# Query-input normalisation of a three-stage token kernel moved from VectorE to ScalarE, with one more GpSimd product

## The chip, the cores and the metric

The kernel runs on the 8 cores of one Trainium2 chip. Each core takes one sequence of 4096 tokens by 1024 features; nothing passes between the cores. The time is that of the device, in microseconds, of the slowest core. The engines of a core are TensorE (PE; its weight loads are shown as PEld), VectorE (DVE), ScalarE (ACT), GpSimd (POOL) and SyncE (SP), each with a queue that it works through in the written order.

## The reference

```python
def _layernorm(x, axis=-1, eps=1e-5):
    m = jnp.mean(x, axis=axis, keepdims=True)
    v = jnp.var(x, axis=axis, keepdims=True)
    return (x - m) / jnp.sqrt(v + eps)

x = x + 0.5 * ffn(_layernorm(x))     # ffn: real(ifft(fft(x) @ w)) + bias
x = x + attn(_layernorm(x))          # q = x @ wq; k = v = x; tril(q k) v, no softmax, 16 heads of 64
x = x + 0.5 * ffn(_layernorm(x))
```

x is (8, 4096, 1024) in fp32. The feed-forward part is linear, so that its Fourier transforms and its complex weight come down to one real 1024 by 1024 matrix. The attention is linear too, with a causal mask.

## The kernel before, in words

**Set-up.** About the first 150 us build the folded feed-forward matrix and the query matrix, each as a pair of fp16 planes (wMX, wMY and wQX, wQY), and write them to SBUF. **Loop.** The 4096 tokens are 32 groups of 128, taken two at a time: 16 pairs P. In pair P the code names six groups: a and b are those of the pair before, a1 (even) and b1 (odd) the pair's own, a2 and b2 the next pair's. For each group there are three stages, k = 1 (first feed-forward), 2 (attention) and 3 (second feed-forward). In pair P, TensorE does stage 3 of a and b, stage 2 of a1 and b1 and stage 1 of a2 and b2. There is no planner; the order of each engine's work is written out by hand (lines 518 to 598 for TensorE, 748 to 774 for ScalarE, 1004 to 1072 for VectorE, 337 to 355 for GpSimd), and the engines are held together by semaphores that count groups.

**One normalised input, stage 2.** VectorE adds the first feed-forward's result to the residual tile R and leaves the row sums in mv (L832, semaphore m_e[1]). ScalarE makes the negative mean (L669) and the sum of squares about it (L675, m_mv). GpSimd adds the epsilon (L304) and raises to the power -0.5 (L307, m_rs), both on one column. VectorE then writes n2 = (R + negative mean) * rstd (`ve_norm`, L797, m_n[2]). TensorE transposes n2 into the PSUM tile ps_T (L362). ScalarE evicts ps_T as the upper fp16 plane qU (L620), and splits n2 itself as vU (L624); VectorE makes the lower planes qV (L808) and vV (L821). TensorE also takes n2 for the attention's state (L426).

**What is shared.** All transposes and all attention scores go through one PSUM tile, ps_T. Before TensorE writes the next transpose into it, `pe_t_read` waits for both planes of the one before: pU of ScalarE (L631) and pV of VectorE (L813). GpSimd adds the output bias to R (`gp_bias`, L312), and may do so only when R has been normalised. The stores of a group wait for its stage-3 sum on VectorE (L836).

**Where the normalisations of stage 2 stand.** Even groups: at the end of a pair, on VectorE between its parts of the attention of b1 (`ve_state(b1)`, then the normalisation of a2, then `ve_att(b1, 1)`). On ScalarE the last of the pair are the variances of a1 and a2, the eviction `sc_round(3, a1)` and the variance of b1. TensorE transposes stage 3 of a1, does two quarters of a feed-forward, and transposes n2 of a2. Odd groups: in the first third of a pair, on VectorE after the statistics of a2. Group 0 is done ahead of the loop. The loop therefore has 15 even and 16 odd normalisations of stage 2, and there is one ahead of it.

Of the kernel before, what the change touches and what calls it, by code (L numbers as in the profile page):

```python
# [7 lines left out]
F32 = mybir.dt.float32  # L8
# [3 lines left out]
AF = mybir.ActivationFunctionType  # L12
ALU = mybir.AluOpType
# [13 lines left out]
NSLOT = 6  # L27
# [10 lines left out]
def build_program():  # L38
    nc = bass.Bass("TRN2", target_bir_lowering=False)
# [13 lines left out]
    with contextlib.ExitStack() as S0:  # L53
        E0 = S0.enter_context
# [86 lines left out]
        rstd = {k: [E0(nc.sbuf_tensor("rstd%d%d" % (k, j), [128, 2], F32)) for j in range(2)]  # L141
# [152 lines left out]
        def gp_rstd(gp, k, g):  # L294
            gp.wait_ge(m_mv[k], g + 1)
            if g >= 2:

                gp.wait_ge(m_n[k], g - 1)
            r2 = rstd[k][g % 2]
            if k == 1:  # L300
                gp.tensor_scalar(r2[:, 0:1], mv[k][g % 2][:, 1:2], EPS, None,
                                 op0=ALU.add).then_inc(m_ve[k], 1)
            else:
                gp.tensor_scalar(r2[:, 0:1], mv[k][g % 2][:, 3:4], 1.0 / D, EPS,  # L304
                                 op0=ALU.mult, op1=ALU.add).then_inc(m_ve[k], 1)
            gp.wait_ge(m_ve[k], g + 1)
            gp.tensor_tensor(r2[:, 1:2], r2[:, 0:1], sexp[:, 0:1], op=ALU.pow).then_inc(m_rs[k], 1)  # L307

# [299 lines left out]
        def sc_round(se, k, g):  # L608
            se.wait_ge(m_t[k], g + 1)
            if k == 2:  # L610
# [11 lines left out]
                if g >= 2:  # L622
                    se.wait_ge(m_o, 2 * (g - 1))
                se.activation(vU[g % 2][:, :], n2[g % 2][:, :], AF.Copy,  # L624
# [38 lines left out]
        def sc_var(se, k, g):  # L663
# [6 lines left out]
            else:  # L670
# [5 lines left out]
                          accum_out=m[:, 3:4]).then_inc(m_mv[k], 1)  # L676

        @block.scalar
        def _(se):
# [67 lines left out]
            sc_var(se, 2, 0)  # L747
            for P in range(NP):
# [4 lines left out]
                if P:  # L753
                    sc_round(se, 3, b)
                sc_round(se, 2, b1)
# [14 lines left out]
                if more:  # L770
                    sc_state(se, b1)
                    sc_var(se, 2, a2)
                sc_round(se, 3, a1)
# [43 lines left out]
        def ve_value(ve, g):  # L817
            ve.wait_ge(m_vu, g + 1)
# [67 lines left out]
        def _(ve):  # L886
# [116 lines left out]
            ve_norm(ve, 2, 0, n2[0])  # L1003
            for P in range(NP):
# [10 lines left out]
                if P:  # L1015
                    ve.wait_ge(m_st, b)
                ve_norm(ve, 2, b1, n2[1])
# [46 lines left out]
                if more:  # L1064
                    ve_state(ve, b1)
                    ve.wait_ge(m_st, a1 + 1)
                    ve_norm(ve, 2, a2, n2[0])
# [62 lines left out]
```

## Time and profile before

| what | us |
|---|---|
| three runs | 1065.6, 1076.58, 1208.93 |
| their median | 1076.58 |
| the profiled execution, whole | 1064.14 |
| its span on the slowest core (core 6) | 1062.6 |
| spans of all cores | 1056.9 to 1062.6 |

One execution was profiled; the durations and instants used below are those of its slowest core. The span runs from the first to the last instruction. The 1.5 us between span and time lie around it. The mean granted TensorE clock is 0.973 on that core, and 1.00 within the loop.

### The profile page before, as it was taken

The numbers are of one execution on the slowest core, as the hardware profiler recorded it, in microseconds if no ns is written. First come the engines' busy times: TensorE is split into PE (matmuls) and PEld (weight loads), VectorE is DVE, ScalarE is ACT, GpSimd is POOL, SyncE is SP. The second block draws the span as 40 slices with busy tenths as digits, with TensorE's granted clock in tenths as the row PEclk, the third lists the DMA queues.
The fourth block names the chain that finished last, engine by engine and source line by source line (L and its number), as shares of the span: only waits on it lengthen the run. The fifth ranks groups of instructions, "written<-read, shape, count | busy, mean of one in ns | idle before, by whom it ended". The sixth has DMA issues, their size and how long they took to land.

```text
span 1062.6 us, 23033 instructions; the slowest of 8 cores (1056.9 to 1062.6 us)
## 1 busy us (share of the span) xinstructions
PE 966.7 (91%) x8660; PEld 656.5 (62%) x8660; DVE 730.6 (69%) x901; ACT 417.6 (39%) x621; POOL 238.6 (22%) x280
## 2 busy tenths in 40 slices
PE   0379558999999999999999999999999999999887
PEld 0367427576766667675757576767676666667563
DVE  4876775867676767767586757586767677777562
ACT  1445532524343434344352524352534243434331
POOL 0001232231313130403131323222131313040211
PEclk9989788999999999999999999999999999999998
DMA  7722320020202010101111010202020202010000
GB/s 237 201 81 80 99 80 2 2 80 2 80 2 81 2 60 22 60 22 40 42 34 48 20 62 1 80 2 80 2 80 2 80 2 80 2 41 2 21 21 40
DMA packets 14843, 52.46 MB, mean 49 GB/s; under 512 B 1552, under 2 KB 1808, under 8 KB 14736
## 3 DMA queue, kind: packets, MB, share of 16 engines
q1 hardware_dynamic: 14736, 50.99, 14.5%
q8 instruction: 72, 1.18, 0.4%
q14 instruction: 35, 0.29, 0.1%
HBM read 34.21 MB, written 16.78 MB: 48 GB/s over the span
## 4 chain that ended last, share of the span: by engine, by line
PE 83%; DVE 7%; ACT 4%; issue 3%; DMA 1%; POOL 1%; SPq 0%; DVEq 0%; ACTq 0%; POOLq 0%
PE ps_A L382 40%; PE ps_A L394 11%; PE ps_A L397 10%; PE ps_T L362 8%; PE ps_T L413 3%; PE ps_B L443 3%; PE ps_S L426 3%; PE ps_B L454 3%; DMA wst<-wib 1%; PE ps_all L473 1%; PE ps_all L475 1%; ACT wQX L744 1%; ACT wMX L735 1%; DVE wQY L998 1%; ACT sqj L675 0%
## 5 line engine op out<-in xcount | busy, mean ns | idle before, releaser
L382 PE MATMUL ps_A<-wMX,pU 128*128 128x512 f16 x1024 | 241.0, 384 | 2.6 <-ACT pU L631 2.6
L382 PE MATMUL ps_A<-wMY,pV 128*128 128x512 f16 x1024 | 236.7, 379 | 0.0
L382 PEld LDWEIGHTS ps_A<-wMX,pU 128*128 128x128 f16 x1024 | 97.6, 99 | 111.6 <-issue 8.6
L382 PEld LDWEIGHTS ps_A<-wMY,pV 128*128 128x128 f16 x1024 | 97.8, 98 | 105.1
L312 POOL TENSOR_TENSOR R<-R,sbias 128x1024 f32<-128x1024 f32 x64 | 150.9, 2370 | 42.0 <-DVE nA L793 21.7
L649 ACT ACTIVATE sX<-sM 128x1024 f16<-128x1024 f32 x64 | 67.6, 1057 | 190.5 <-DVE sM L853 139.4
L841 DVE SCALAR_TENSOR_TENSOR qY<-ps_A,qX 128x512 f16<-128x512 f32 x64 | 44.3, 692 | 137.2 <-ACT qX L640 137.2
L394 PE MATMUL ps_A<-qU,wQX 128*128 128x256 f16 x1024 | 134.8, 275 | 2.8 <-DVE qV L808 2.8
L397 PE MATMUL ps_A<-qV,wQY 128*128 128x256 f16 x1024 | 134.4, 275 | 0.0
L304 POOL TENSOR_SCALAR rstd<-mv 128x1 f32<-128x1 f32 x64 | 12.2, 191 | 532.7 <-ACT sqj L675 532.7
L394 PEld LDWEIGHTS ps_A<-qU,wQX 128*128 128x128 f16 x1024 | 98.4, 99 | 20.9 <-issue 3.0
L397 PEld LDWEIGHTS ps_A<-qV,wQY 128*128 128x128 f16 x1024 | 101.0, 99 | 12.4
L631 ACT ACTIVATE pU<-ps_T 128x1024 f16<-128x1024 f32 x64 | 65.5, 1024 | 103.6 <-PE ps_T L362 103.6
L813 DVE SCALAR_TENSOR_TENSOR pV<-pU,ps_T 128x1024 f16<-128x1024 f16 x64 | 78.2, 1221 | 29.1 <-ACT pU L631 29.1
L640 ACT ACTIVATE qX<-ps_A 128x512 f16<-128x512 f32 x64 | 37.6, 588 | 132.9 <-PE ps_A L397 132.9
L853 DVE TENSOR_TENSOR sM<-ps_T,smask 128x1024 f32<-128x1024 f32 x64 | 78.0, 1219 | 16.3 <-PE ps_T L413 16.1
L362 PE MATMUL ps_T<-sid,nA 128*128 128x128 f32 x512 | 69.6, 281 | 13.7 <-DVE pV L813 11.0
L862 DVE SCALAR_TENSOR_TENSOR sY<-sM,sX 128x1024 f16<-128x1024 f32 x64 | 78.0, 1219 | 4.8 <-ACT sX L649 4.8
L675 ACT ACTIVATE sqj<-R,mv 128x1024 f32<-128x1024 f32 x64 | 73.5, 1149 | 5.9
L473 PE MATMUL ps_all<-tU,gX 128*128 128x512 f32 x64 | 27.7, 433 | 49.6 <-DVE gY L941 43.1
L362 PEld LDWEIGHTS ps_T<-sid,nA 128*128 128x128 f32 x512 | 60.3, 145 | 20.2 <-issue 14.3
L620 ACT ACTIVATE qU<-ps_T 128x1024 f16<-128x1024 f32 x32 | 32.8, 1024 | 86.8 <-PE ps_T L362 86.8
(103 smaller groups left out, 1373.7 us busy)
## 6 DMA issues: line engine op xcount, KB each, us to landing
R<-x SPq DMA_DIRECT2D x32, 512.0 KB, 4.1
out<-R SPq DMA_DIRECT2D x32, 512.0 KB, 2.6
wqA<-wq SPq DMA_DIRECT2D x8, 512.0 KB, 6.6
tst<-tab SPq DMA_DIRECT2D x2, 1024.0 KB, 8.6
wst<-wra SPq DMA_DIRECT2D x4, 512.0 KB, 7.7
wst<-wrb SPq DMA_DIRECT2D x4, 512.0 KB, 8.9
wst<-wia SPq DMA_DIRECT2D x4, 512.0 KB, 10.4
wst<-wib SPq DMA_DIRECT2D x4, 512.0 KB, 11.5
```

The lines of the kernel that those rows point to most:

```text
L312: gp.tensor_tensor(r[:, :], r[:, :], sbias[:, :], op=ALU.add).then_inc(m_b[k], 1)
L362: last = pe.matmul(ps_T[:, 128 * i:128 * (i + 1)], src[:, 128 * i:128 * (i + 1)], sid[:, :], is_transpose=True, start=(i % 4 == 0), stop=( ...
L382: last = pe.matmul(ps_A[a][:, 512 * h:512 * (h + 1)], plane[:, 128 * kb:128 * (kb + 1)], w[:, 1024 * kb + 512 * h:1024 * kb + 512 * (h + 1 ...
L394: pe.matmul(slot, tile128(wQX, kb, ob), qU[:, 256 * kb:256 * (kb + 1)], start=(kb == 0), stop=False)
L397: last = pe.matmul(slot, tile128(wQY, kb, ob), qV[:, 256 * kb:256 * (kb + 1)], start=False, stop=(kb == 7))
L631: se.activation(pU[i % 3][:, :], ps_T[:, :], AF.Copy, scale=1.0 / SPH).then_inc(m_pu[k], 1)
L649: se.activation(sX[g % 2][:, 1024 * w:1024 * (w + 1)], sM[n % 2][:, :], AF.Copy, scale=SPH - 1.0).then_inc(m_ax, 1)
L675: se.activation(sqj[:, :], R[g % NSLOT][:, :], AF.Square, bias=m[:, 2:3], accum_out=m[:, 3:4]).then_inc(m_mv[k], 1)
L813: ve.scalar_tensor_tensor(pV[i][:, :], pU[i][:, :], 1.0 - SPH, ps_T[:, :], op0=ALU.mult, op1=ALU.add).then_inc(m_pv[k], 1)
L841: ve.scalar_tensor_tensor(qY[:, 512 * b:512 * (b + 1)], ps_A[b // 2][:, 512 * (b % 2):512 * (b % 2 + 1)], QK * SPH, qX[:, 512 * b:512 * (b ...
L853: ve.tensor_tensor(sM[n % 2][:, :].rearrange("p (h q) -> p h q", q=128), src[:, :].rearrange("p (h q) -> p h q", q=128), smask[:, :].unsqu ...
L862: ve.scalar_tensor_tensor(sY[g % 2][:, 1024 * w:1024 * (w + 1)], sM[n % 2][:, :], SPH, sX[g % 2][:, 1024 * w:1024 * (w + 1)], op0=ALU.mult ...
```

## The change

Normalising stage 2 moves from VectorE to ScalarE: n2 = rstd * R + (rstd * negative mean), as one Identity activation with both the scale and the bias read from a column of the small tile rstd. The bias is made by one more GpSimd product on one column, behind the power, which itself it waits for. The semaphore m_rs[2] now counts two for each group. The small tiles rstd have four columns instead of two. On VectorE the 32 calls are taken out with the waits ahead of them. On ScalarE `sc_norm2` stands: after the variance of group 0 ahead of the loop; for odd groups after `sc_round(3, b)` and ahead of `sc_round(2, b1)`; for even groups after the variance of a2 and ahead of `sc_round(3, a1)`.

```diff
@@ -138,7 +138,7 @@
                 for k in (1, 2, 3)}
         mv = {k: [E0(nc.sbuf_tensor("mv%d%d" % (k, j), [128, 4], F32)) for j in range(2)]
               for k in (1, 2, 3)}
-        rstd = {k: [E0(nc.sbuf_tensor("rstd%d%d" % (k, j), [128, 2], F32)) for j in range(2)]
+        rstd = {k: [E0(nc.sbuf_tensor("rstd%d%d" % (k, j), [128, 4], F32)) for j in range(2)]
                 for k in (1, 2, 3)}
 
         with contextlib.ExitStack() as S1:
@@ -305,6 +305,10 @@
                                  op0=ALU.mult, op1=ALU.add).then_inc(m_ve[k], 1)
             gp.wait_ge(m_ve[k], g + 1)
             gp.tensor_tensor(r2[:, 1:2], r2[:, 0:1], sexp[:, 0:1], op=ALU.pow).then_inc(m_rs[k], 1)
+            if k == 2:
+                gp.wait_ge(m_rs[2], 2 * g + 1)
+                gp.tensor_tensor(r2[:, 2:3], r2[:, 1:2], mv[2][g % 2][:, 2:3],
+                                 op=ALU.mult).then_inc(m_rs[2], 1)
 
         def gp_bias(gp, k, g):
             r = R[g % NSLOT]
@@ -621,6 +625,7 @@
                               scale=1.0 / SPH).then_inc(m_pu[2], 1)
                 if g >= 2:
                     se.wait_ge(m_o, 2 * (g - 1))
+                se.wait_ge(m_n[2], g + 1)
                 se.activation(vU[g % 2][:, :], n2[g % 2][:, :], AF.Copy,
                               scale=1.0 / SPH).then_inc(m_vu, 1)
                 return
@@ -674,6 +679,16 @@
             se.wait_ge(m_mu[k], g + 1)
             se.activation(sqj[:, :], R[g % NSLOT][:, :], AF.Square, bias=m[:, 2:3],
                           accum_out=m[:, 3:4]).then_inc(m_mv[k], 1)
+
+        def sc_norm2(se, g):
+            se.wait_ge(m_rs[2], 2 * g + 2)
+            r2 = rstd[2][g % 2]
+            if g >= 2:
+                se.wait_ge(m_t[2], g - 1)
+                se.wait_ge(m_st, g - 1)
+                se.wait_ge(m_vv, g - 1)
+            se.activation(n2[g % 2][:, :], R[g % NSLOT][:, :], AF.Identity, bias=r2[:, 2:3],
+                          scale=r2[:, 1:2]).then_inc(m_n[2], 1)
 
         @block.scalar
         def _(se):
@@ -745,6 +760,7 @@
                               AF.Copy, scale=sc_(1, 2)).then_inc(m_qx, 1)
             se.wait_ge(m_sz, 4)
             sc_var(se, 2, 0)
+            sc_norm2(se, 0)
             for P in range(NP):
                 a, b, a1, b1, a2, b2 = [2 * P - 2 + i for i in range(6)]
                 more = P < NP - 1
@@ -752,6 +768,7 @@
                 sc_var(se, 2, b1)
                 if P:
                     sc_round(se, 3, b)
+                sc_norm2(se, b1)
                 sc_round(se, 2, b1)
                 if more:
                     sc_round(se, 1, a2)
@@ -770,6 +787,7 @@
                 if more:
                     sc_state(se, b1)
                     sc_var(se, 2, a2)
+                    sc_norm2(se, a2)
                 sc_round(se, 3, a1)
                 sc_var(se, 3, b1)
             sc_round(se, 3, NG - 1)
@@ -815,6 +833,7 @@
                                     op1=ALU.add).then_inc(m_pv[k], 1)
 
         def ve_value(ve, g):
+            ve.wait_ge(m_n[2], g + 1)
             ve.wait_ge(m_vu, g + 1)
             if g >= 2:
                 ve.wait_ge(m_o, 2 * (g - 1))
@@ -1000,7 +1019,6 @@
                                         op0=ALU.mult, op1=ALU.subtract).then_inc(m_qy, 1)
             ve.wait_ge(m_dsm, 32)
             ve_ffn(ve, 1, 0, 0)
-            ve_norm(ve, 2, 0, n2[0])
             for P in range(NP):
                 a, b, a1, b1, a2, b2 = [2 * P - 2 + i for i in range(6)]
                 more = P < NP - 1
@@ -1012,9 +1030,6 @@
                 ve_value(ve, a1)
                 if more:
                     ve_stats(ve, a2)
-                if P:
-                    ve.wait_ge(m_st, b)
-                ve_norm(ve, 2, b1, n2[1])
                 if P:
                     ve_rest(ve, 3, b)
                     ve_ffn(ve, 3, a, 0)
@@ -1063,8 +1078,6 @@
                 ve_att(ve, b1, 0)
                 if more:
                     ve_state(ve, b1)
-                    ve.wait_ge(m_st, a1 + 1)
-                    ve_norm(ve, 2, a2, n2[0])
                 ve_att(ve, b1, 1)
                 ve_rest(ve, 3, a1)
                 if more:
```

## Rows read from the trace of the kernel before

**Rows 1.** The page: busy us (share of the span) of each engine, xinstructions.

```profile
PE 966.7 (91%) x8660; PEld 656.5 (62%) x8660; DVE 730.6 (69%) x901; ACT 417.6 (39%) x621; POOL 238.6 (22%) x280
```

**Rows 2.** TensorE waits, 182 to 1000 us: who for whom, us, times, longest.

```profile
PE ps_B L443 <- issue: 2.3, 13, 0.2
PE ps_B L443 <- DVE R L881: 0.9, 2, 0.5
PE ps_T L413 <- DVE qY L841: 0.2, 1, 0.2
PE ps_B L454 <- DVE sY L862: 0.2, 1, 0.2
```

**Rows 3.** Stretch in mid-loop: us, busy us by engine (count), clock, DMA, GB/s.

```profile
539.00:595.00 56.00, 55.83 (x530) 37.50 (x529) 39.64 (x51) 22.56 (x35) 14.26 (x17) 1.00 0.11 39
```

**Rows 4.** Timeline at a pair's end, even group: start us, us, instruction, [idle].

```profile
535.39 0.19 POOL L304 TENSOR_SCALAR rstd<-mv 128x1 f32<-128x1 f32 x1 [2.18 <-ACT sqj L675]
...
535.73 0.55 POOL L307 TENSOR_TENSOR rstd<-rstd,sexp 128x1 f32<-128x1 f32 x1
...
536.39 0.81 DVE L797 TENSOR_SCALAR n<-R,mv,rstd 128x1024 f32<-128x1024 f32 x1 [0.28 <-POOL rstd L307]
...
537.28 1.02 ACT L631 ACTIVATE pU<-ps_T 128x1024 f16<-128x1024 f32 x1 [2.11 <-PE ps_T L362]
537.41 2.36 POOL L312 TENSOR_TENSOR R<-R,sbias 128x1024 f32<-128x1024 f32 x1 [1.13 <-DVE n L797]
...
538.41 1.22 DVE L813 SCALAR_TENSOR_TENSOR pV<-pU,ps_T 128x1024 f16<-128x1024 f16 x1 [0.42 <-ACT pU L631]
...
540.42 1.04 PE L362 MATMUL ps_T<-sid,n 128*128 128x128 f32 x8
...
541.67 1.02 ACT L620 ACTIVATE qU<-ps_T 128x1024 f16<-128x1024 f32 x1 [1.84 <-PE ps_T L362]
542.59 1.05 ACT L624 ACTIVATE vU<-n 128x1024 f16<-128x1024 f32 x1
```

**Rows 5.** Timeline in a pair's first third, odd group.

```profile
547.40 0.55 POOL L307 TENSOR_TENSOR rstd<-rstd,sexp 128x1 f32<-128x1 f32 x1
...
547.66 1.02 ACT L631 ACTIVATE pU<-ps_T 128x1024 f16<-128x1024 f32 x1 [0.82 <-PE ps_T L362]
...
550.80 1.04 PE L362 MATMUL ps_T<-sid,n 128*128 128x128 f32 x8
```

**Rows 6.** Timeline of the start of the loop, groups 0 and 1.

```profile
150.62 0.57 POOL L307 TENSOR_TENSOR rstd<-rstd,sexp 128x1 f32<-128x1 f32 x1
151.30 0.81 DVE L797 TENSOR_SCALAR n<-R,mv,rstd 128x1024 f32<-128x1024 f32 x1 [5.40 <-POOL rstd L307]
...
152.26 1.94 PE L362 MATMUL ps_T<-sid,n 128*128 128x128 f32 x8 [7.88 <-DVE n L797]
...
158.24 0.55 POOL L307 TENSOR_TENSOR rstd<-rstd,sexp 128x1 f32<-128x1 f32 x1
...
159.31 0.81 DVE L797 TENSOR_SCALAR n<-R,mv,rstd 128x1024 f32<-128x1024 f32 x1
...
160.27 1.94 PE L362 MATMUL ps_T<-sid,n 128*128 128x128 f32 x8 [6.07 <-DVE n L797]
...
163.49 1.22 DVE L808 SCALAR_TENSOR_TENSOR qV<-qU,ps_T 128x1024 f16<-128x1024 f16 x1 [1.65 <-ACT qU L620]
...
164.97 0.45 PE L362 MATMUL ps_T<-sid,nA 128*128 128x128 f32 x1 [2.75 <-DVE qV L808]
```

**Rows 7.** Groups of instructions: line, operation, shapes xcount, busy us, mean ns.

```profile
L624 ACT ACTIVATE vU<-n 128x1024 f16<-128x1024 f32 x32 | 33.5, 1048 | 0.0
...
L744 ACT ACTIVATE wQX<-wqB,scal 128x1024 f16<-128x1024 f32 x4 | 4.3, 1136 | 0.0
...
L680 ACT ACT_TABLE_LOAD x1 | 1.3, 1283 | 1.1 <-PEq L39 1.1
```

## The prediction

> **What bounds the kernel now.** I read the page's busy times first. TensorE is busy for 966.7 of 1062.6 us, VectorE for 730.6 [rows 1]. That is a mean over a set-up, a loop of 16 pairs of token groups and a tail, so the stages come next. In a 56 us stretch in mid-loop, which is a hair more than one pair, TensorE is busy for 55.83 us at full granted clock, VectorE for 39.64, ScalarE for 22.56, GpSimd for 14.26 [rows 3]. The waits of TensorE over the steady part, 182 to 1000 us, are the third view: 2.3 + 0.9 + 0.2 + 0.2 = 3.6 us in 818 [rows 2]. In the loop TensorE is thus the bound, and an engine beside it matters only where it makes TensorE late. Moving work from VectorE (71% busy there) to ScalarE (40%) frees nothing that the end waits for. What is left to read is the distance between each moved result and TensorE's need for it, at the places where the query's input is normalised.
>
> **The change, part by part.** It removes 32 VectorE normalisations of 0.81 us, adds 32 GpSimd products on one column and 32 ScalarE activations, and moves the normalisation's place in three queues.
>
> Price of the activation. No row shows one with a scale and a bias read from tensors both. A plain copy takes 1048 ns, one with its scale from a tensor 1136 [rows 7], so a tensor operand adds 88 ns; with two of them I take 1136 + 88 = 1224 ns. From below it could cost 1136 (the second is free), from above 1400. The Trainium skill, "ScalarE: Activation LUTs", What ACT_TABLE_LOAD costs, gives 186 + 0.833 ns an element and about 93 ns for each pointer operand, by which it would be 1225 ns; no run here shows two pointers yet.
>
> Price of the product. The one-column operation without a power takes 0.19 us, the one with a power 0.55 [rows 4]. It is a multiplication, so I take 0.22 us, with 0.55 as the upper end. It must wait for the power in front of it, as the power waits for the addition in front of it: 535.39 + 0.19 to 535.73, a gap of 0.15 us [rows 4]. I take 0.15 again between GpSimd and ScalarE; VectorE follows GpSimd after 0.11 (535.73 + 0.55 to 536.39).
>
> The even group (loop's end, 15 times). Before, the power ends at 536.28 and VectorE has normalised by 537.20 [rows 4]. After: product 536.43 to 536.65, activation 536.80 to 538.02. TensorE needs this input at 540.42, so the result itself is in time. But the activation stands in ScalarE's queue, and behind it waits the eviction pU of the third stage, which starts at 537.28 now. Successive ScalarE operations overlap a little in the trace (qU runs from 541.67 to 542.69, vU behind it starts at 542.59 [rows 4]); with 0.09 of this pU starts at 538.02 - 0.09 = 537.93, 0.65 us later. VectorE's rest pV follows pU: from 538.41 to 539.06, so it ends at 540.28. TensorE's next transpose into the same PSUM tile waits for pV. Its distance from a late rest can be read in the start: qV ends at 164.71 and the transpose begins at 164.97, 0.26 us [rows 6]. So it can begin at 540.54, where it begins at 540.42 now: **0.12 us lost in each of 15 pairs, 1.8 us.** With a 1136 ns activation it is 0.03 us and with a 1400 ns activation and a 0.55 us product 0.63 us: 0.5 to 9.5 us in all.
>
> What else waits behind the activation there: the variance of the third stage's odd group, 0.65 us later, then its normalisation on VectorE, which has over 4 us until TensorE transposes it. In GpSimd's queue the bias addition of the third stage waits for the normalisation and starts at 538.2 instead of 537.41 [rows 4]; the next small operation behind it is held by the same late variance, so nothing more comes of it. VectorE's last attention residue of the pair, which stood behind the normalisation, can start earlier; nothing that TensorE waits for hangs on it.
>
> The odd group (first third of a pair). The power ends at 547.95, the product at 548.32. ScalarE has pU of the third stage in front, 547.66 to 548.68, so the activation runs from 548.59 to 549.81. The transpose is due at 550.80 [rows 5]: with 0.15 us on the way, 0.84 us of cover are left. Cost nothing, here 15 times (the last pair has the same distance); the cover goes if the activation or the power is that much later. GpSimd's bias addition moves by 1.0 us, and its reader, VectorE's sum of the second feed-forward, comes over 7 us later. The first-stage power on GpSimd moves by 0.4 us and is read 2 us later.
>
> The start. Here TensorE does wait for the normalised input, 7.88 and 6.07 us [rows 6], so every delay is paid. Group 0: the power ends at 151.19, product 151.34 to 151.56, activation 151.71 to 152.93, transpose at 153.08 instead of 152.26, **0.82 us**. Group 1 inherits it, since its variance stands behind the eviction of group 0 on ScalarE: power until 159.61, product 159.76 to 159.98, activation 160.13 to 161.35, transpose 161.50 instead of 160.27. VectorE gave away 0.52 us there before (158.79 to 159.31, it was at statistics), so the two cost 1.23 us together, not 1.64. The bounds are 0.8 and 2.6 us.
>
> The columns added to the six small tiles move all later tiles by 48 bytes in a partition. No row shows an effect of an address; I take none, and hold 1 us to either side for it. No DMA is moved, and stores follow the third stage's sums, which do not move.
>
> Sum: 1.8 + 1.2 = 3.0 us on the profiled execution's 1064.1, that is 1067.1. The lowest run shown, 1065.6, lies 1.5 above that execution, the median of the three, 1076.6, 12.4 above. One of the three is far off, so I go by the lowest: 1067.1 + 1.5 = 1068.6, say **1069 us**.
>
> **The rivals.** *Relief of VectorE pays.* VectorE is freed of 0.81 us twice a pair, and TensorE waits on it 3.2 us in the loop, the first two of [rows 2]. If all of that goes and the even group costs nothing, the time is 1064.1 + 1.2 - 3.2 = 1062.1, with the 1.5 about 1063.6. Against it: these waits come ahead of the moved operation in the queue, at a residue that does not stand behind a normalisation. It can't be more, as 3.6 us is all the waiting that there is.
>
> *ScalarE's chain is the bound at the pair's end.* Activation and product are at their upper ends: 9.5 + 2.6 us, so 1076.2, and 1077.7 with the 1.5. For it: the cover is thin, 540.42 less 539.63 for a delay of 0.65 and a way of 0.26. Against it: the power's price does not fit a product.
>
> *The activation changes tables (the slower side).* The new function is none of those that the kernel uses. If it is not in the loaded table, it needs one load ahead of it and one back for the copy behind it, of 1.28 us each; the trace shows a single load [rows 7]. At the pair's end the delay of pU becomes 0.65 + 2.57 = 3.22, the loss 0.12 + 2.57 = 2.69 us, 40 in 15 pairs; the odd group runs out of its 0.84 by 0.44 with the first load, 7 in all, and the start pays 4. That is 1064 + 3 + 51 = 1118, or 1099 where the first load hides in the wait for the power. It decides over 2% (21.3 us) from a delay of pU of about 1.9 us. The Trainium skill, "ScalarE: Activation LUTs", Table sets, says that cheap functions like identity and copy are in every set, by which no load comes; it also prices a switch at 2.66 us with its drain, and by that the two at the pair's end would cost 5.3 each time and the whole near 1150. The trace agrees as far as it goes: copies and squares live with one load.
>
> *It does not do what it says*: the normalisation's place costs nothing at all in the loop. Then 1065.3, or 1066.8 with the 1.5; this is inside the forecast.
>
> **How the numbers follow.** Forecast, with the free case in it, 0.76; relief 0.08; upper ends 0.11; table 0.03; 0.02 for something unseen. A change within 2% can't be told from none by a measurement of this kernel. Faster needs 21 us and no more than 3.6 are to be had: 0.01, out of the unseen. Slower by over 2%: the table's 0.03 and the other 0.01 of the unseen, 0.04. Same: 0.95. The range starts at the relief case less the address's 1 us, 1062, and reaches past the upper ends, 1077.7; as the median of runs lay as far as 11 us above the lowest, and that may come again on top of 3, it goes to 1080. The likeliest case by itself is 1066 to 1072.
>
> **What would show it.** In the changed profile: activations near 1.22 us and one table load; a product near 0.2 us; TensorE waiting at the query's even transpose for pV, 0.1 to 0.2 us a pair, in a new row of its waits; a period longer by the same; transposes of the start at 153.1 and 161.5; VectorE's busy time down by 26 us, ScalarE's up by 39, with the span not following either. It would be wrong if a second table load appears, if the odd group's transpose waits, or if the period falls below the old one.

## The result, and the profile after

The changed kernel is a little slower. Each was run 20 times; the ratio to the kernel before is 1.0045, with a 95% interval of 1.0028 to 1.0062; on the kernel before's median, 1065.3 us, that is 4.8 us. In some executions of either kernel a few cores have a mean granted clock of 0.96 or less and take at least 10 us longer, so the ratio leaves out such runs where they are clear (five of the changed kernel's 20, at 1130 to 1236 us), and means over cores below take only those at 0.970 or more. The medians of all 20 runs are 1072.8 and 1065.3 us, and the lowest runs 1067.4 and 1064.4. The 1076.6 us shown for the kernel before was the middle of three runs and lies 11 us above the median of twenty. The profiled execution took 1072.8 us, with a span of 1071.2.

The page of the changed kernel, its busy times (the same columns as in [rows 1]):

```profile
PE 970.5 (91%) x8660; PEld 656.1 (61%) x8660; DVE 706.0 (66%) x869; ACT 456.4 (43%) x653; POOL 241.1 (23%) x312
```

VectorE went down from 730.6 to 706.0 us, ScalarE up from 417.6 to 456.4, GpSimd from 238.6 to 241.1, and TensorE's busy time hardly moved. So far this is the forecast. There is one load of an activation table, as before.

TensorE's waits over the steady part, 182 to 1010 us (columns as in [rows 2], slowest core):

```profile
PE ps_B L447 <- DVE R L900: 2.2, 5, 0.5
PE ps_B L447 <- issue: 1.7, 10, 0.2
PE ps_T L366 <- issue: 0.8, 5, 0.2
PE ps_T L366 <- DVE pV L831: 0.2, 1, 0.2
```

The wait in front of the transpose (L366) is new, as expected, but its two rows add up to 1.0 us only, with 0.2 of it put down to pV, and the first row has grown. That isn't where the length of a pair is read: a matmul behind a short wait shows little idle time, since the one ahead of it is drawn up to its modelled end. The length of a pair is read from the spacing of the same instruction in two pairs. The even eviction qU comes every 55.88 us before and every 56.22 to 56.24 us after (the median of 14 spacings on each core), on all eight cores. The other stages are read in the same way. Evictions qU of groups 1, 3 and 31 on a core of both kernels on which the mean granted clock was 0.980, core 1; first the kernel before:

```profile
161.89 1.02 ACT L620 ACTIVATE qU<-ps_T 128x1024 f16<-128x1024 f32 x1 [4.62 <-PE ps_T L362]
...
215.62 1.02 ACT L620 ACTIVATE qU<-ps_T 128x1024 f16<-128x1024 f32 x1 [3.36 <-PE ps_T L362]
...
998.55 1.02 ACT L620 ACTIVATE qU<-ps_T 128x1024 f16<-128x1024 f32 x1 [3.36 <-PE ps_T L362]
```

and the changed kernel:

```profile
163.64 1.02 ACT L624 ACTIVATE qU<-ps_T 128x1024 f16<-128x1024 f32 x1 [2.24 <-PE ps_T L366]
...
217.03 1.02 ACT L624 ACTIVATE qU<-ps_T 128x1024 f16<-128x1024 f32 x1 [2.23 <-PE ps_T L366]
...
1004.76 1.02 ACT L624 ACTIVATE qU<-ps_T 128x1024 f16<-128x1024 f32 x1 [2.23 <-PE ps_T L366]
```

| stretch, core 1 | before | after | difference | forecast |
|---|---|---|---|---|
| start to the first pU of the set-up | 123.22 | 123.55 | +0.3 | 0 |
| from there to qU of group 1 | 38.67 | 40.09 | +1.4 | +1.2 |
| qU of group 1 to qU of group 3 | 53.73 | 53.39 | -0.3 | +0.1 |
| qU of group 3 to qU of group 31 (14 pairs) | 782.93 | 787.73 | +4.8 | +1.7 |
| from there to the end | 59.4 | 57.9 | -1.5 | 0 |
| span | 1058.0 | 1062.7 | +4.7 | +3.0 |

The first row is the start of the first pU (L631 before, L636 after) in the timeline of that core, the last the span less the start of qU of group 31, and the others are differences of the starts above, as 998.55 - 215.62 = 782.93. The loop, at 0.34 us a pair, is the loss. Where it comes from is seen at a pair's end. The timeline of the changed kernel there (slowest core):

```profile
542.28 0.55 POOL L307 TENSOR_TENSOR rstd<-rstd,sexp 128x1 f32<-128x1 f32 x1
...
542.61 1.07 PE L366 MATMUL ps_T<-sid,nA 128*128 128x128 f32 x8
...
542.97 0.19 POOL L310 TENSOR_TENSOR rstd<-rstd,mv 128x1 f32<-128x1 f32 x1
...
543.42 1.24 ACT L690 ACTIVATE n<-R,rstd 128x1024 f32<-128x1024 f32 x1 [1.70 <-POOL rstd L310]
...
544.69 1.02 ACT L636 ACTIVATE pU<-ps_T 128x1024 f16<-128x1024 f32 x1
544.87 2.35 POOL L316 TENSOR_TENSOR R<-R,sbias 128x1024 f32<-128x1024 f32 x1 [1.71 <-ACT n L690]
...
545.81 1.22 DVE L831 SCALAR_TENSOR_TENSOR pV<-pU,ps_T 128x1024 f16<-128x1024 f16 x1 [2.09 <-ACT pU L636]
...
547.29 1.06 PE L366 MATMUL ps_T<-sid,n 128*128 128x128 f32 x8
...
548.56 1.02 ACT L624 ACTIVATE qU<-ps_T 128x1024 f16<-128x1024 f32 x1 [1.32 <-PE ps_T L366]
```

This answers to [rows 4]. GpSimd's power ends at 542.83 and the product at 543.16. The activation starts at 543.42 and is drawn for 1.24 us, and pU starts 1.27 us after it, at 544.69. pV follows and ends at 547.03, and the transpose begins at 547.29, 0.26 behind it as in the start before. From the transpose to qU it is 1.27 us here and 1.25 in [rows 4]. So the order of things is the one that was forecast, and each of its distances can be measured. TensorE itself shows the loss at this place. From its transpose for the third stage (of nA) to the one for the query (of n2) it is 4.68 us here, 542.61 to 547.29. In the kernel before it is 4.36 us, to 540.42 in [rows 4] from this one (core 6):

```profile
536.06 1.07 PE L362 MATMUL ps_T<-sid,nA 128*128 128x128 f32 x8
```

The start, in answer to [rows 6]:

```profile
153.98 0.19 POOL L310 TENSOR_TENSOR rstd<-rstd,mv 128x1 f32<-128x1 f32 x1
154.26 1.24 ACT L690 ACTIVATE n<-R,rstd 128x1024 f32<-128x1024 f32 x1 [1.49 <-POOL rstd L310]
...
161.30 0.19 POOL L304 TENSOR_SCALAR rstd<-mv 128x1 f32<-128x1 f32 x1 [7.13 <-ACT sqj L680]
161.97 0.55 POOL L307 TENSOR_TENSOR rstd<-rstd,sexp 128x1 f32<-128x1 f32 x1 [0.48 <-POOL rstd L304]
...
162.95 1.24 ACT L690 ACTIVATE n<-R,rstd 128x1024 f32<-128x1024 f32 x1 [1.81 <-POOL rstd L310]
```

Between the product's end at 154.17 and the activation are 0.09 us, not the 0.26 of a pair's end. In group 1 the power (161.97) starts 0.67 us after the addition in front of it (161.30), where 0.34 is usual.

The two new operations over the whole run (columns as in [rows 7]):

```profile
L690 ACT ACTIVATE n<-R,rstd 128x1024 f32<-128x1024 f32 x32 | 39.6, 1239 | 29.3 <-POOL rstd L310 29.1 <-issue 0.2
...
L310 POOL TENSOR_TENSOR rstd<-rstd,mv 128x1 f32<-128x1 f32 x32 | 6.1, 189 | 4.6
```

The end is told by the granted clock. Two stretches on core 1, the 12 us after qU of group 1 and what follows qU of group 31; columns as in [rows 3], the clock is the third value from the right. The kernel before:

```profile
161.89:173.89 12.00, 9.40 (x68) 8.24 (x69) 7.06 (x9) 4.61 (x5) 4.87 (x4) 0.72 0.00 0
...
998.55:1057.90 59.35, 46.27 (x432) 30.72 (x432) 26.75 (x32) 14.36 (x22) 6.17 (x6) 0.96 0.09 37
```

The changed kernel:

```profile
163.64:175.64 12.00, 9.41 (x72) 8.37 (x73) 7.52 (x9) 4.61 (x5) 4.88 (x4) 0.76 0.00 0
...
1004.76:1062.70 57.94, 44.67 (x432) 29.88 (x432) 26.75 (x32) 14.35 (x22) 6.49 (x7) 0.98 0.09 38
```

In the tail the same 432 matmuls were worked through at a mean clock of 0.98 instead of 0.96, and TensorE was busy for 44.67 instead of 46.27 us. In the first stretch the clock is 0.76 instead of 0.72. In the changed kernel's execution core 1 has a span of 1062.7 us at a mean granted clock of 0.980, and core 7, the slowest, 1071.2 us at 0.972. Within one kernel the span goes with this mean: in the 21 executions of the changed kernel for which it is known, the cores at 0.980 have a median span of 1063.8 us, those at 0.977 one of 1065.6, at 0.975 1068.1 and at 0.972 1071.2. In the kernel before the cores at 0.980 have 1057.9 us, at 0.977 1061.0 and at 0.973 1062.7. The time of a run is its slowest core's, so it depends on how the eight fall. To compare kernels, the text below therefore also gives the mean span of all cores whose mean clock was 0.970 or more: 1065.6 us for the changed kernel and 1060.9 for the kernel before (474 cores of 86 executions), a difference of 4.7. Within that group the mean still holds the tail, which in one execution of the kernel before runs from 59.3 to 63.1 us by core; so it can tell 3 us between kernels, and not 1.

### The profile page after: what moved, and what is told of

Read it like the earlier page. It is cut to its first block, busy times and chain, and to the rows that moved or that the text cites. A ratio compares the mean times of both kernels' runs of the same rounds, so it can differ in the third digit from the quotient of the medians.

```text
span 1071.2 us, 23189 instructions; the slowest of 8 cores (1062.7 to 1071.2 us)
## 1 busy us (share of the span) xinstructions
PE 970.5 (91%) x8660; PEld 656.1 (61%) x8660; DVE 706.0 (66%) x869; ACT 456.4 (43%) x653; POOL 241.1 (23%) x312
## 4 chain that ended last, share of the span: by engine, by line
PE 80%; DVE 8%; ACT 5%; issue 4%; DMA 1%; POOL 1%; SPq 0%; DVEq 0%; ACTq 0%; POOLq 0%
PE ps_A L386 37%; PE ps_A L398 11%; PE ps_A L401 10%; PE ps_T L366 8%; PE ps_T L417 3%; PE ps_B L447 3%; PE ps_S L430 3%; PE ps_B L458 2%; DMA wst<-wib 1%; ACT sqj L680 1%; PE ps_all L477 1%; PE ps_all L479 1%; ACT wQX L759 1%; ACT wMX L750 1%; DVE sM L872 1%
## 5 line engine op out<-in xcount | busy, mean ns | idle before, releaser
L316 POOL TENSOR_TENSOR R<-R,sbias 128x1024 f32<-128x1024 f32 x64 | 151.0, 2370 | 60.7 <-ACT n L690 37.5
L636 ACT ACTIVATE pU<-ps_T 128x1024 f16<-128x1024 f32 x64 | 65.6, 1025 | 69.8 <-PE ps_T L366 69.5
L366 PE MATMUL ps_T<-sid,nA 128*128 128x128 f32 x512 | 69.4, 280 | 13.7 <-DVE pV L831 11.0
L366 PEld LDWEIGHTS ps_T<-sid,nA 128*128 128x128 f32 x512 | 60.0, 145 | 20.3 <-issue 14.3
L855 DVE SCALAR_TENSOR_TENSOR R<-ps_A,scal,R 128x1024 f32<-128x1024 f32 x32 | 41.1, 1284 | 32.6 <-PE ps_A L386 32.6
```

Source lines behind the costliest of these rows:

```text
L316: gp.tensor_tensor(r[:, :], r[:, :], sbias[:, :], op=ALU.add).then_inc(m_b[k], 1)
L366: last = pe.matmul(ps_T[:, 128 * i:128 * (i + 1)], src[:, 128 * i:128 * (i + 1)], sid[:, :], is_transpose=True, start=(i % 4 == 0), stop=( ...
L636: se.activation(pU[i % 3][:, :], ps_T[:, :], AF.Copy, scale=1.0 / SPH).then_inc(m_pu[k], 1)
```

## The experiments

Thirteen kernels ran. The ratio of whole runs is that of the slowest cores. For these kernels its interval is 0.6% wide or more, too wide for the effects expected, and several ratios lie below 1 (0.983 the lowest) though no kernel has a shorter pair. The verdicts go by the stretches of the timeline, with the mean span beside them. "14 pairs" is the distance from qU of group 3 to qU of group 31; it and the start are medians over the cores at 0.970 or more.

| kernel | a pair, us | 14 pairs, us | to qU of group 1, us | mean span, us (cores) | ratio of runs (95%) |
|---|---|---|---|---|---|
| before | 55.88 | 782.9 | 38.67 | 1060.9 (474) | |
| changed | 56.22 | 787.8 | 40.09 | 1065.6 (144) | 1.0045 (1.0028 to 1.0062) |
| even groups only | 56.22 | 788.7 | 38.67 | 1064.2 (86) | 0.9997 (0.9943 to 1.0051) |
| odd groups only | 55.89 | 784.0 | 38.67 | 1060.8 (82) | 0.9977 (0.9932 to 1.0023) |
| rstd tiles wider only | 55.89 | 782.9 | 38.67 | 1060.9 (56) | 0.9962 (0.9914 to 1.0009) |
| product only | 55.89 | 783.3 | 39.26 | 1060.1 (68) | 0.9974 (0.9916 to 1.0032) |
| one column operand | 56.13 | 786.6 | 39.91 | 1066.5 (42) | 1.0070 (1.0021 to 1.0118) |
| the same, no product | 55.88 | 783.5 | 38.90 | 1061.8 (60) | 1.0035 (0.9987 to 1.0083) |
| waits ahead | 56.06 | 785.7 | 40.08 | 1063.7 (26) | 0.9873 (0.9822 to 0.9925) |
| activation behind pU | 56.09 | 786.8 | 40.09 | 1066.5 (80) | 1.0021 (0.9976 to 1.0067) |
| and groups 0 and 1 on VectorE | 56.18 | 787.3 | 38.67 | 1064.7 (86) | 1.0013 (0.9963 to 1.0063) |
| behind pU, GpSimd's order turned | 57.12 | 801.5 | 40.09 | 1080.9 (23) | none |
| and groups 0 and 1 on VectorE | 57.20 | 801.5 | 38.67 | 1081.7 (52) | 1.0138 (1.0037 to 1.0239) |
| behind pU, order turned, kept apart | 55.88 | 783.4 | 40.10 | 1062.1 (14) | none |
| and groups 0 and 1 on VectorE | 55.89 | 783.8 | 38.68 | 1061.3 (32) | 0.9827 (0.9797 to 0.9857) |

The pair is the median spacing of the even evictions. In every kernel, the one before included, a few single pairs are 0.2 to 0.65 us longer, which is why 14 pairs are a little more than 14 medians; what makes these single pairs longer is not known.

**Which place costs.** Two kernels do the change for one place only (`ACTG` is the set of groups that get the product and are normalised on ScalarE; the others keep VectorE's calls; part of the edit):

```diff
+ACTG = set(range(3, NG, 2))     # odd; the other kernel: range(2, NG, 2)
 def sc_norm2(se, g):
+    if g not in ACTG:
+        return
...
+    if b1 not in ACTG:
+        if P:
+            ve.wait_ge(m_st, b)
+        ve_norm(ve, 2, b1, n2[1])
```

Odd groups: 

> Only the odd groups from 3 on are normalised on ScalarE; even groups and groups 0 and 1 stay on VectorE. Theory: this place has cover, so the pair is 55.88 us and the start as before; ratio 1.000. Rival A (any activation with its product costs the loop): pair 56.0 to 56.1, ratio 1.002. Rival C (relief of VectorE pays): under 55.85, ratio below 1.000.

Even groups: 

> Only the even groups from 2 on are normalised on ScalarE, ahead of the eviction pU as in the change; all others stay on VectorE. Theory: the pair is 56.22 us, the start as before, so +0.34 x 15 = 5.1 us, ratio 1.0045 to 1.005. Rival A (half of the loss is at the odd place): 56.05. Rival D (the measured loss comes from the start and the tail's clock, not the loop): ratio 1.000 although the pair is longer.

Measured: 55.89 and 56.22 us a pair. The even place has all of the loss of the median pair and the odd place none. Summed over 14 pairs the odd kernel is 1.1 us longer than the kernel before all the same, through four longer single pairs (by the odd evictions 56.53, 56.09, 56.23 and 56.15 on core 2, where the kernel before has 56.11 and 56.16 on core 1); the even kernel has about as much on top of its 0.34 a pair. Relief of VectorE pays nothing that can be seen: with 15 operations fewer on VectorE the odd kernel's pair is not below 55.88, and its mean span is 1060.8 against 1060.9 us. The even kernel's mean span is 3.3 us longer where 15 pairs give 5.1; in its profiled execution the tail is 57.6 to 60.7 us by core, where the kernel before has 59.3 to 63.1, so the rest comes back there, as in the table of stretches above. Its ratio of whole runs, 0.9997, is what the last rival named, but with 0.5% to either side it can't decide; the loss of 0.34 a pair with the start unchanged, and the mean span, speak against that rival.

**Addresses.** Kernel before, edit:

```diff
-rstd = ... [128, 2], F32
+rstd = ... [128, 4], F32
```

> The kernel before with nothing changed but the small rstd tiles at four columns, so that all later tiles lie 48 bytes further in a partition. Theory: no effect, pair 55.88 us, ratio 1.000. Rival B (addresses): pair above 55.9, ratio 1.001 or more.

Measured: 55.89 us, 14 pairs in 782.9, mean span 1060.9. No effect.

**The product alone.** The kernel before with the product (and the wider tiles that hold it), and VectorE's normalisation waiting for it (`m_rs[2]` at 2g + 2):

> The kernel before with the GpSimd product added and VectorE's normalisation of the query's input waiting for it (its result unused). Theory: a product and its wait are 0.33 us; in the loop they are covered, pair 55.88; at the start group 0 pays 0.33 and group 1 next to nothing more, since VectorE was 0.5 us late there, so +0.3 us, ratio 1.000. Rival A (the product alone costs the loop): pair 56.0 or more, ratio 1.002.

Measured: the loop is as before. The start is 0.59 us longer, not 0.3: group 0 pays 0.33, and group 1 0.25 more, because its power started 0.66 us after the addition in front of it instead of 0.34, as in the changed kernel. It happens once, at group 1: in these two kernels and in the one with one column operand (0.67), and not in the kernel before or in the one without the product (0.34 in both). So it comes with the product; what holds GpSimd back was not found.

**How large each part is.** The activation with one column operand, and then without the product as well (the mean is left out of the normalised input in both):

```diff
-AF.Identity, bias=r2[:, 2:3], scale=r2[:, 1:2]
+AF.Copy, scale=r2[:, 1:2]
...
-gp.tensor_tensor(r2[:, 2:3], r2[:, 1:2], mv[2][g % 2][:, 2:3], op=ALU.mult)
```

> The changed kernel with a Copy whose scale alone is read from a column (the mean is left out of the normalised input); it still waits for the product. Theory on the size of the pair-end loss: the second column operand costs 0.09 us of the activation's 1.24, so it takes 1.14 and the pair 56.13. If the late start after GpSimd (0.26 us against VectorE's 0.11) and the missing overlap with pU (0.12 us) also belong to the second operand or to the function, they go too and the pair falls to 55.9 to 56.0; if they are ScalarE's own with any column operand they stay.

> As the one with the Copy, and without the GpSimd product. Theory: 0.33 us less delay of pU than with the product, so the pair-end loss is gone, pair 55.88, and the start's loss falls by 0.33 in each group; ratio 1.000 to 1.001. Rival: if the pair stays above 56.0, the product is not on the path that makes pU late.

Measured: 56.13 and 55.88 us. The second operand costs 0.09 us in a pair. Without the product and its wait, 0.33 us, the remaining loss of 0.25 is gone. The start fell by 1.0 us, from 39.91 to 38.90, and not by the 0.66 expected: the late power of group 1 is gone as well. Timeline of the kernel without the product at a pair's end (core 4):

```profile
536.10 0.55 POOL L312 TENSOR_TENSOR rstd<-rstd,sexp 128x1 f32<-128x1 f32 x1
...
536.90 1.15 ACT L693 ACTIVATE n<-R,rstd 128x1024 f32<-128x1024 f32 x1 [1.37 <-POOL rstd L312]
...
538.07 1.02 ACT L637 ACTIVATE pU<-ps_T 128x1024 f16<-128x1024 f32 x1
...
540.79 1.04 PE L367 MATMUL ps_T<-sid,n 128*128 128x128 f32 x8
```

The power ends at 536.65; the activation starts 0.25 us later, with one column operand as with two, and pU starts 1.17 us after it, 0.02 behind its drawn end. So both the late start and the missing overlap are there without the second operand and without Identity. The query's transpose comes at 540.79, 4.36 us after the third stage's, as in the kernel before.

**The late start.** The changed kernel with its waits in another order:

```diff
 def sc_norm2(se, g):
-    se.wait_ge(m_rs[2], 2 * g + 2)
     r2 = rstd[2][g % 2]
     if g >= 2:
         se.wait_ge(m_t[2], g - 1)
         se.wait_ge(m_st, g - 1)
         se.wait_ge(m_vv, g - 1)
+    se.wait_ge(m_rs[2], 2 * g + 2)
```

> The changed kernel with one thing moved: in front of the activation, the three waits for the older readers of its output buffer (always long met) stand ahead of the wait for GpSimd instead of behind it. Theory on the size: of the 0.22 us by which the pair-end loss exceeds the 0.12 forecast, 0.16 is these waits, passed one after another once GpSimd has released the queue (0.26 us from the product's end to the activation at the pair's end, 0.10 at the start where there are none). So the activation starts 0.10 us after the product and the pair is 56.06 us. Rival: the 0.26 belongs to ScalarE's reading of two columns, or to the engine having been idle: 56.22 stays.

Measured: 56.06 us. Timeline (core 4):

```profile
537.54 0.19 POOL L310 TENSOR_TENSOR rstd<-rstd,mv 128x1 f32<-128x1 f32 x1
537.82 1.24 ACT L690 ACTIVATE n<-R,rstd 128x1024 f32<-128x1024 f32 x1 [1.53 <-POOL rstd L310]
...
539.09 1.02 ACT L636 ACTIVATE pU<-ps_T 128x1024 f16<-128x1024 f32 x1
```

The product ends at 537.73 and the activation starts at 537.82, 0.09 us later. Three waits that had long been met cost 0.16 us in each pair, because they stood behind the one that is met last. The 14 pairs fell by 2.1 us against the changed kernel and the mean span by 1.9.

**Taking the activation out of pU's way.** The changed kernel, and then the same with groups 0 and 1 left on VectorE:

```diff
+                sc_round(se, 3, a1)
                 if more:
                     sc_norm2(se, a2)
-                sc_round(se, 3, a1)
```

> The changed kernel with the even groups' activation moved behind the third stage's eviction pU on ScalarE. Theory (the whole loop loss is pU standing behind the activation at a pair's end): the mid-loop pair goes from 56.22 us back to 55.88, the start keeps its loss (second qU 1.4 us later after the first pU than in the kernel before), so the time is about 1.0 us over the kernel before, ratio 1.001. Rival A (the longer way of the normalised input itself, GpSimd product and activation, makes TensorE's transpose late): the pair stays at 56.2 or grows, as the input comes still later; ratio 1.005 or more. Rival B (something spread over the loop, such as moved addresses): 56.22 stays, ratio 1.0045.

> The activation behind pU, and groups 0 and 1 left on VectorE. Theory: no loss is left, pair 55.88, start as before, ratio 1.000 (0.999 to 1.001). Rival C (relief of VectorE pays once the losses are off): 2 to 3 us less than before, ratio 0.997 to 0.998. Rival B (addresses): ratio over 1.002.

Measured: 56.09 and 56.18 us a pair, not 55.88. (In the second kernel most pairs are 56.07 or 56.08, and the median lies between these and the longer single ones; so the two are alike.) The transpose at the pair's end is back in time, 4.36 us after the third stage's, so this step in the theory held, but the pair lost 0.2 us somewhere else. Timeline of the first kernel (core 4), from the even activation to the odd group:

```profile
541.71 1.23 ACT L697 ACTIVATE n<-R,rstd 128x1024 f32<-128x1024 f32 x1
...
542.84 0.19 ACT L682 ACTIVATE sqj<-mv 128x2 f32<-128x2 f32 x1
...
543.14 2.36 POOL L321 TENSOR_TENSOR R<-R,sbias 128x1024 f32<-128x1024 f32 x1 [3.03 <-ACT n L697]
...
545.93 0.55 POOL L312 TENSOR_TENSOR rstd<-rstd,sexp 128x1 f32<-128x1 f32 x1
...
546.59 0.81 DVE L823 TENSOR_SCALAR nA<-R,mv,rstd 128x1024 f32<-128x1024 f32 x1 [3.45 <-POOL rstd L312]
...
551.27 1.00 ACT L641 ACTIVATE pU<-ps_T 128x1024 f16<-128x1024 f32 x1
...
553.07 1.24 ACT L697 ACTIVATE n<-R,rstd 128x1024 f32<-128x1024 f32 x1 [0.80 <-POOL rstd L315]
...
554.46 1.07 PE L371 MATMUL ps_T<-sid,n 128*128 128x128 f32 x8
554.52 2.36 POOL L321 TENSOR_TENSOR R<-R,sbias 128x1024 f32<-128x1024 f32 x1 [0.69 <-ACT n L697]
...
555.79 1.64 DVE L819 TENSOR_SCALAR nA<-R,mv,rstd 128x1024 f32<-128x1024 f32 x1
```

GpSimd's bias addition (L321) waits for the even group's normalised input and starts at 543.14. The power of the third stage's odd group stands behind it and ends at 546.48. VectorE's normalisation nA can start only at 546.59, after the eviction qU at 545.17; in the changed kernel it starts 0.1 us before qU. Everything after it on VectorE moves, up to the sum that ScalarE's variance waits for, and the odd activation ends at 554.31: the odd transpose starts at 554.46, 9.29 us after qU, where 9.13 is the usual distance (550.80 - 541.67 in [rows 4, 5]). These 0.16 us are most of the loss. My theory that the loss was pU's place alone fell: it is a place in three queues. The last row shows a second thing: VectorE's next nA takes 1.64 us instead of 0.81, and the bias addition runs beside it.

**GpSimd's order.** The next kernels let the odd group's small operations pass the addition:

```diff
-                gp_bias(gp, 3, a1)
                 gp_rstd(gp, 3, b1)
+                gp_bias(gp, 3, a1)
```

> As the kernel with the activation behind pU (pair 56.09), and on GpSimd the small operations of the third stage's odd group moved ahead of the bias addition of its even group. Theory: what remained there came through GpSimd's queue: the bias addition of 2.36 us waits for the later normalised input, the power of the odd group stands behind it and ends 2.0 us late, VectorE's normalisation waits for it and pushes the next pair's first VectorE operations, until the odd transpose is 0.18 late. With the order turned the pair is 55.88 and only the start's loss stays, ratio about 1.001. Rival: the odd transpose is late by the activation's own way on ScalarE; then the pair stays at 56.09.

> As the one before, and groups 0 and 1 left on VectorE. Theory: pair 55.88, the distance from the first eviction of the set-up to the second qU back from 40.1 to 38.7 us; nothing is lost against the kernel before and nothing won, ratio 1.000. Rival C (relief of VectorE pays once nothing is lost): 1 us or more less on cores of the same granted clock.

Measured: 57.12 and 57.20 us a pair, the worst of all, and 801.5 us for 14 pairs in both. Both expectations missed. Timeline of the first (core 4):

```profile
550.65 0.55 POOL L312 TENSOR_TENSOR rstd<-rstd,sexp 128x1 f32<-128x1 f32 x1
...
551.16 2.35 POOL L321 TENSOR_TENSOR R<-R,sbias 128x1024 f32<-128x1024 f32 x1
551.30 2.76 DVE L823 TENSOR_SCALAR nA<-R,mv,rstd 128x1024 f32<-128x1024 f32 x1 [2.54 <-POOL rstd L312]
...
561.11 1.06 PE L371 MATMUL ps_T<-sid,n 128*128 128x128 f32 x8 [1.01 <-ACT n L697]
561.17 2.36 POOL L321 TENSOR_TENSOR R<-R,sbias 128x1024 f32<-128x1024 f32 x1 [0.69 <-ACT n L697]
561.42 2.66 DVE L819 TENSOR_SCALAR nA<-R,mv,rstd 128x1024 f32<-128x1024 f32 x1
```

and its longest TensorE wait between 210 and 1000 us:

```profile
PE ps_T L371 <- ACT n L697: 14.6, 14, 1.3
```

The power does end early, at 551.20. But the bias addition starts at 551.16, and VectorE's normalisation, which starts at 551.30, is drawn for 2.76 us. It ends at 554.06, 0.55 us after the addition. The same happens at the odd place: addition 561.17 to 563.53, normalisation 561.42 to 564.08. The VectorE operation is over only when GpSimd's is, each time by the same 0.55 us. TensorE then waits for the odd group's input in each of 14 pairs, 14.6 us.

**Keeping the two apart.** One wait more:

```diff
                 gp_rstd(gp, 3, b1)
+                gp.wait_ge(m_n[3], b1 + 1)
                 gp_bias(gp, 3, a1)
```

> As the kernel with GpSimd's order turned (pair 57.12), with one more wait: GpSimd's bias addition of the third stage's even group starts only when VectorE has normalised the odd group. Theory formed from that kernel: VectorE's normalisation there took 2.76 us instead of 0.81, as long as the bias addition ran beside it, since the two cannot go on together; kept apart, the normalisation is 0.81 us again, it starts 0.5 us after the even eviction qU instead of 0.6 before it, the odd group's activation is back in its cover, and the pair is 55.9 us. Rival: the 2.76 us come from something else (late data, the moved order); then it stays long and the pair above 56.5. The start keeps its loss of 1.4 us, so the time is about 1 us over the kernel before on cores of the same granted clock.

> As the one before, with groups 0 and 1 on VectorE. Theory: pair 55.9, start 38.7 us, so the kernel before's time within 0.5 us on cores of the same granted clock. Rival C (relief of VectorE pays once nothing is lost): at least 1 us less there.

Measured: 55.88 and 55.89 us. Timeline of the first (core 1):

```profile
541.50 0.81 DVE L824 TENSOR_SCALAR nA<-R,mv,rstd 128x1024 f32<-128x1024 f32 x1 [2.54 <-POOL rstd L312]
...
542.52 2.35 POOL L321 TENSOR_TENSOR R<-R,sbias 128x1024 f32<-128x1024 f32 x1 [1.13 <-DVE nA L824]
...
550.13 1.04 PE L372 MATMUL ps_T<-sid,n 128*128 128x128 f32 x8
...
551.62 0.80 DVE L820 TENSOR_SCALAR nA<-R,mv,rstd 128x1024 f32<-128x1024 f32 x1
```

The normalisation takes 0.81 us again at both places, the addition starts after it, and the odd transpose comes at its usual distance. Of the collision and the order, the collision was the cause of the 57.12 us. The mean span is 1062.1 us, and with the first two groups on VectorE 1061.3, the kernel before's 1060.9 within the spread of a core (1.6 us); the 14 pairs of this last kernel are 0.9 us over those of the kernel before. Nothing is won by the lighter VectorE, so no version here beats the kernel before.

## Why the prediction was right or wrong

**Right.** The bound: TensorE, in every version; 25 us off VectorE brought no gain. The even place costs, the median pair at the odd place is covered, and the addresses and the tables cost the loop nothing (one-place kernels, wider tiles, one table load). The product costs the loop nothing ahead of VectorE's normalisation, and 0.25 us a pair ahead of ScalarE's, where pU stands behind it. The chain at the pair's end, activation, pU, pV, transpose, was the one named, and 1224 ns for the activation was 1239; the product took 0.19 us for 0.22. The rivals of relief and of tables did not come. The relief rival was priced too high to begin with: it took the first two of [rows 2], 3.2 us, as waits for VectorE, but the first, 2.3 us, is put down to "issue"; the three rows that name VectorE sum to 1.3.

**Wrong in size: the loss in a pair, 0.12 forecast and 0.34 measured.** The step that failed is the even group's term, 0.12 us in each of 15 pairs, 1.8 us; the runs showed 0.34, which is 5.1. Over the 14 pairs between groups 3 and 31 it is 1.7 forecast and 4.8 measured. The delay of pU was put at 0.65 us. It is made up like this:

| part | forecast | measured |
|---|---|---|
| product, with its wait | 0.37 | 0.33 |
| GpSimd's end to the activation | 0.15 | 0.26 |
| activation's start to pU's start | 1.13 | 1.27 |
| together, from the power's end | 1.65 | 1.86 |

0.21 us more of delay, and none of it had cover, because the 0.53 us of cover were already used up: hence 0.12 + 0.21 = 0.33. Two sizes in this term were wrong. One is the 0.15 us between GpSimd and ScalarE. It was taken from another wait without counting the three older waits that the diff puts behind it; moving these gave 0.16 back. The other is the 0.09 us of overlap between the activation and pU, read from a pair of operations that overlap. Here there was none (0.02 to 0.03 the other way), with either function and one operand or two. Why is open. The traces narrow it: in the kernel with the activation behind pU the same activation overlaps with the small copy behind it (end 542.94, start 542.84), and pU overlaps with the read-out of the squares in front of it (end 551.37, start 551.27), by 0.10 each. So neither of the two operations rules it out by itself. The kernel before has one pair of neighbours without overlap, too: sU and the small operation behind it, 0.02 us apart in all 14 pairs. The forecast's bounds for this term, 0.5 to 9.5 us, held the 5.1.

**Wrong: the start,** 1.23 forecast and 1.42 measured. Group 0 cost 0.75 for 0.82. Group 1 cost 0.67 more where 0.41 was forecast; 0.33 of it is the late power of group 1, which comes with the product and which no row of before hinted at.

**Missing: what comes back.** In the first pair some 0.7 us: with its even place at 0.34 it should be 0.3 us longer, and is 0.3 shorter. In both kernels TensorE is at the lower level of its clock, 1.2 GHz, when it comes out of the waits of the start (granted 0.50 on core 1, from 152 to 167 us before and from 154 to 169 after); in the 12 us after qU of group 1 the mean is 0.72 before and 0.76 after, 0.04 x 12 = 0.5 us at full clock. So less of the work behind that qU is done at the low level. The give-back goes with the late start: the medians of this stretch over the cores are 53.9 us before and 54.1 in both one-place kernels, whose start is early, and 53.4 in the changed kernel and 53.2 with the waits ahead, whose start is 1.4 later. That the clock is the cause is a reading, not a test. In the tail it is 1.5 us on core 1, again at the clock (0.96 and 0.98), and 1.5 in the mean of the eight cores as well (61.7 and 60.1). Which clock a core gets there differs between the cores of one execution; what the change has to do with it is open.

**The statement on what can be told.** The text called anything within 2% no change. With twenty runs on either side the interval is from 0.28% to 0.62%, and the changed kernel is clearly slower. That step failed too: the change was small, and could be told from none. The forecast's sum, +3.0 us, had the sign right; the headline, "no change", did not say so. Its 1069 us beside a shown median of 1076.6 even reads as faster; the sum was rightly made on the profiled execution and the lowest run, and the median of twenty runs, 1065.3, shows that the 1.5 us added for it were about right.

## What to carry to other kernels

Before an operation is moved to an idle engine, write down who stands behind it in that engine's queue and what these are waited for: here the moved operation was in time by over 2 us, and the eviction behind it was not. Put the wait that is met last directly ahead of the instruction, after the ones that are long met. When an addition on GpSimd and a normalisation on VectorE can meet, look at the drawn length of the VectorE operation; an odd-looking wait on GpSimd may be what keeps them apart.

## What the runs showed of the hardware that was not expected

**GpSimd and VectorE exclude each other in these two operations.** VectorE's fp32 normalisation (0.81 us) beside GpSimd's 2.36 us bias addition took 2.76 us when it started 0.14 us after it, 2.66 when 0.25 after, and 1.64 when 1.27 after. In the kernel with the order turned and in the one with the activation behind pU, the ends of all 42 such normalisations (core 4, 14 pairs) lie 0.54 to 0.56 us after that of the addition, also of the one that is drawn as starting 0.05 us ahead of it. The addition itself kept its 2.35 us. The Trainium skill, "SBUF — State Buffer", SBUF: two separate sides, says of the port pair that the two engines share that it is an exclusive lock for a whole instruction, which a VectorE operation in a 2-port mode and a GpSimd operation contend for. By that rule the later one waits for the end of the first; the trace agrees for the end, and the drawn start shows that the waiting is counted as the operation's own time. The Trainium skill, "SBUF — State Buffer", Who interferes with whom, says that a VectorE operation with at most one input in SBUF and in no such mode does not contend with GpSimd. The trace agrees there too: pV in the changed kernel (545.81, inputs pU and PSUM) ran beside the addition (544.87) in its usual 1.22 us. vV, whose inputs vU and n2 are both in SBUF, took 1.39 us instead of 1.22 in the kernel kept apart, where it starts 2.04 us after an addition and 0.31 before its end.

**Waits that are met are not free behind one that is not.** Three of them took 0.16 us on ScalarE between GpSimd's end and the activation.

**A short loss hides in the waits view.** 0.34 us a pair are 4.8 us over 14 pairs, and TensorE's rows for the transpose sum to 1.0 us.
